# Transfers placed a step earlier in the sync queue, and a value projection written to PSUM with four edges innermost

### What does this kernel compute?

```python
h = jnp.maximum(_layernorm(x), 0.0)
def layer(x, src, tgt, edge_attr, ...):          # x is h here
    hn = _layernorm(x, ln1_g, ln1_b)
    q, k, v = (hn @ W + b for each of q, k, v).reshape(n, 2, 64)
    e = (edge_attr @ We).reshape(-1, 2, 64)
    kj = k[src] + e
    vj = v[src] + e
    alpha = jnp.sum(q[tgt] * kj, axis=-1) / math.sqrt(64)
    ex = jnp.exp(alpha - segment_max(alpha, tgt)[tgt])
    a = ex / (segment_sum(ex, tgt)[tgt] + 1e-08)
    agg = segment_sum(a[:, :, None] * vj, tgt)
    out = agg.reshape(n, 128) @ Wp + bp + x
    o = _layernorm(out, ln2_g, ln2_b)
    return gelu(o @ W1 + b1) @ W2 + b2 + out
return x + layer(h, ...)
```

### What does the change do?

The tables of SyncE's places are computed anew: most copies of gathered blocks and fetches of finished rows stand one or two steps earlier, and the first copy stands ahead of the loop. The scatter groups are listed explicitly; all but the last three blocks go in pairs, the last three alone. TensorE writes the values of four edges per partition so that in PSUM they lie side by side within each channel, where before each edge's 128 channels lay side by side. VectorE's multiply by the shares reads that bank in the order in which it lies and writes runs of four elements; before it wrote single elements eight apart.

```diff
+        ALONE = 3
+        groups = [(2 * p, 2) for p in range((B - ALONE) // 2)] + [(b, 1) for b in range(B - ALONE, B)]
+
+        def slot(i):
+            return (i + 1) % GR
+
+        def scattered_by(i):
+            return 16 * ET * sum(n for k, (_, n) in enumerate(groups[:i]) if slot(k) == slot(i))
...
-            def fetch_rows(p):
-                g, n = (p + 1) % GR, min(2 * p + 2, B) - 2 * p
-                sp.wait_ge(rows_stored, 16 * (2 * p + n))
-                if p >= GR:
-                    sp.wait_ge(scattered[g], 16 * 2 * ET * (p // GR))
+            def fetch_rows(i):
+                b, n = groups[i]
+                g = slot(i) * XT
+                sp.wait_ge(rows_stored, 16 * (b + n))
+                if i >= GR:
+                    sp.wait_ge(scattered[slot(i)], scattered_by(i))
                 else:
-                    sp.wait_ge(ends_stored, 16 * (NP - 2 + min((p + 1) // 2, 2)))
...
+                    sp.wait_ge(ends_stored, 16 * (NP - 2 + min((i + 1) // 2, 2)))
...
-            keep_at = {11 * (p - NODE_PAIRS) // 5: p for p in range(NODE_PAIRS, NP - 2)}
-            LAST = 11 * (NP - 2 - NODE_PAIRS) // 5
+            keep_at = {53 * (p - NODE_PAIRS) // 25 - 1: p for p in range(NODE_PAIRS, NP - 2)}
+            LAST = 53 * (NP - 2 - NODE_PAIRS) // 25 - 1
             keep_at.update({LAST: NP - 2, LAST + 1: NP - 1})
             fetch_at = {LAST - 1: (0,), LAST + 1: (1, 2), LAST + 2: (3,)}
-            for p in range(GR, NP):
-                at = min(max(LAST + 3 + 10 * (p - GR) // 9, 2 * p + 4), B + 1)
-                fetch_at[at] = fetch_at.get(at, ()) + (p,)
+            for i in range(GR, len(groups)):
+                at = max(LAST + 2 + 13 * (i - GR) // 12, sum(groups[i]) + 1)
+                fetch_at[at] = fetch_at.get(at, ()) + (i,)
+            keep_pair(keep_at.pop(-1))
...
-            for p in range(NP - 3):
-                scatter_rows(p)
+            for i in range(len(groups) - ALONE - 1):
+                scatter_rows(i)
...
                 for h in range(2):
                     if not first:
                         pe.wait_ge(wv_ready, 2 * b - 1 + h)
+                    v = v_ps[h][:, :].rearrange("p (c t) -> p t c", t=4)
                     for j in range(4):
-                        ins = pe.matmul(v_ps[h][:, j * P:(j + 1) * P],
+                        ins = pe.matmul(v[:, j, :],
                                         srcT[:, h, j * P:(j + 1) * P],
                                         wkv_s[:, 1, :], start=True, stop=True)
...
                     dve.tensor_tensor(
-                        weighted[:, :, 4 * h:4 * h + 4].rearrange("p (g c) t -> p t g c", g=H),
-                        v_ps[h][:, :].rearrange("p (t g c) -> p t g c", g=H, c=C),
-                        share[:, 4 * h:4 * h + 4, :].unsqueeze(3).broadcast_to([P, 4, H, C]),
+                        weighted[:, :, 4 * h:4 * h + 4].rearrange("p (g c) t -> p g c t", g=H),
+                        v_ps[h][:, :].rearrange("p (g c t) -> p g c t", g=H, c=C),
+                        share[:, 4 * h:4 * h + 4, :].rearrange("p t g -> p g t").unsqueeze(2)
+                        .broadcast_to([P, H, C, 4]),
                         ALU.mult).then_inc(wv_ready, 1)
```

More of the change, by code:

```diff
@@ L470, in _ @@
             load_ends(3, 1, 1)
-            def fetch_rows(p):
-                g, n = (p + 1) % GR, min(2 * p + 2, B) - 2 * p
-                sp.wait_ge(rows_stored, 16 * (2 * p + n))
-                if p >= GR:
-                    sp.wait_ge(scattered[g], 16 * 2 * ET * (p // GR))
-                else:
-                    sp.wait_ge(ends_stored, 16 * (NP - 2 + min((p + 1) // 2, 2)))
-                sp.dma_start(G[:, g * XT:g * XT + n * ET, :],
-                             edge_rows[:, 2 * p * ET:(2 * p + n) * ET, :]).then_inc(rows_in[g], 16)
-            keep_at = {11 * (p - NODE_PAIRS) // 5: p for p in range(NODE_PAIRS, NP - 2)}
-            LAST = 11 * (NP - 2 - NODE_PAIRS) // 5
+            def fetch_rows(i):
[4 more added lines that the diff above has]
+                    sp.wait_ge(scattered[slot(i)], scattered_by(i))
+                else:
+                    sp.wait_ge(ends_stored, 16 * (NP - 2 + min((i + 1) // 2, 2)))
+                sp.dma_start(G[:, g:g + n * ET, :], edge_rows[:, b * ET:(b + n) * ET, :])\
+                  .then_inc(rows_in[slot(i)], 16)
+            keep_at = {53 * (p - NODE_PAIRS) // 25 - 1: p for p in range(NODE_PAIRS, NP - 2)}
+            LAST = 53 * (NP - 2 - NODE_PAIRS) // 25 - 1
             keep_at.update({LAST: NP - 2, LAST + 1: NP - 1})
             fetch_at = {LAST - 1: (0,), LAST + 1: (1, 2), LAST + 2: (3,)}
-            for p in range(GR, NP):
-                at = min(max(LAST + 3 + 10 * (p - GR) // 9, 2 * p + 4), B + 1)
-                fetch_at[at] = fetch_at.get(at, ()) + (p,)
+            for i in range(GR, len(groups)):
+                at = max(LAST + 2 + 13 * (i - GR) // 12, sum(groups[i]) + 1)
+                fetch_at[at] = fetch_at.get(at, ()) + (i,)
+            keep_pair(keep_at.pop(-1))
             for s in range(B - 5):
                 step(s, s % 2, (s + 4) // 2, full=s + 3 < FULL_EA, rows=s >= 2)
-                for p in fetch_at.get(s, ()):
-                    fetch_rows(p)
+                for i in fetch_at.get(s, ()):
+                    fetch_rows(i)
                 if s in keep_at:
@@ L537, in _, with scatter_rows @@
             last_row = pool.to_reg(N - 1)
[L539 to L546, removed]
+            def scatter_rows(i):
+                b, n = groups[i]
+                g = slot(i)
+                pool.wait_ge(rows_in[g], 16 * (i // GR + 1))
+                for t in range(n * ET):
                     pool.indirect_dma_start(
-                        out, bass.IndirectOffsetOnAxis(ap=scati[:, j:j + 1], axis=0),
+                        out, bass.IndirectOffsetOnAxis(ap=scati[:, b * ET + t:b * ET + t + 1], axis=0),
                         G[:, g * XT + t, :], None, bounds_check=last_row, oob_is_err=False)\
                         .then_inc(scattered[g], 16)
-            for p in range(NP - 3):
-                scatter_rows(p)
+            for i in range(len(groups) - ALONE - 1):
+                scatter_rows(i)
             pool.wait_ge(state_stored[0], 16 * (B // 2 + 1))
@@ L564, in _ @@
                 .then_inc(f_in, 16)
-            for p in range(NP - 3, NP):
-                scatter_rows(p)
+            for i in range(len(groups) - ALONE - 1, len(groups)):
+                scatter_rows(i)
             pool.wait_ge(f_row, 1)
@@ L571, in _ @@
             for g in range(GR):
-                pool.wait_ge(scattered[g], 16 * ET * sum(pairs_size(p) for p in range((g - 1) % GR, NP, GR)))
+                pool.wait_ge(scattered[g], 16 * ET * sum(n for i, (_, n) in enumerate(groups)
+                                                         if slot(i) == g))
             pool.wait_ge(f_out, 16)
```

### What does the profiler show before the change?

The page is one execution under the profiler, slowest core; times in us unless marked ns, Lnnn a source line. Parts: engine busy times, 40 slices in busy tenths (PEclk is TensorE's granted clock), DMA queues, the critical chain, the costliest instruction groups (busy, mean ns, idle before and its releaser), DMA issues.

```text
span 1536.4 us, 26759 instructions
## 1 busy us (share of the span) xinstructions
PE 1195.8 (78%) x6932; PEld 912.0 (59%) x6932; DVE 1375.5 (90%) x5323; ACT 1110.1 (72%) x2805; POOL 1143.2 (74%) x1189
## 2 busy tenths in 40 slices
PE   1688777777788888898888887888888888888840
PEld 1355444444455587777766766766767777767620
DVE  7999999999998679989899999999999999998840
ACT  2787777777777567777777787787787887777520
POOL 7777777777777777777767777747777777777775
PEclk9998999898999868988999999899898999998855
DMA  6365555555553434444344444444444434442420
GB/s 151 99 177 163 163 163 163 164 155 167 140 157 112 133 106 137 151 136 143 117 149 151 150 154 153 146 160 154 135 135 135 135 121 134 136 148 93 130 65 14
DMA packets 101540, 210.99 MB, mean 137 GB/s; under 512 B 28594, under 2 KB 40855, under 8 KB 95275
## 3 DMA queue, kind: packets, MB, share of 16 engines
q1 hardware_dynamic: 63632, 174.95, 35.4%
q0 software_dynamic: 37840, 35.32, 9.6%
HBM read 110.55 MB, written 103.51 MB: 139 GB/s over the span
## 4 chain that ended last, share of the span: by engine, by line
DVE 30%; POOL 24%; PE 20%; issue 13%; ACT 11%; SPq 1%; DMA 1%; DVEq 0%; POOLq 0%
POOL out L547 24%; ACT DO L826 7%; DVE rec L1309 3%; PE hid_ps L619 3%; PE k_ps L619 3%; DVE yst L1169 2%; PE v_ps L627 2%; PE tp L603 2%; DVE xst L1153 2%; DVE DO L1085 2%; DVE z L1217 2%; DVE raw L1224 2%; PE q_ps L627 2%; DVE hid L1286 2%; ACT L835 2%
## 5 line engine op out<-in xcount | busy, mean ns | idle before, releaser
L547 POOL DMA_INDIRECT out<-G,scati x392 | 387.8, 989 | 133.8 <-issue 119.2
L524 POOL DMA_INDIRECT G<-in_x,srci x392 | 375.9, 959 | 128.9 <-issue 118.6
L524 POOL DMA_INDIRECT G<-in_x,dstg x392 | 375.1, 957 | 119.5 <-issue 119.5
L826 ACT ACTIVATE DO<-DX,dnm 128x64 f32<-128x64 f32 x800 | 195.7, 334 | 0.0
L1085 DVE SCALAR_TENSOR_TENSOR DO<-DO,drs,bp_b 128x64 f32<-128x64 f32 x800 | 165.8, 282 | 0.0
L681 PEld LDWEIGHTS tp<-wq_s,DO 65*128 65x128 f32 x784 | 115.4, 219 | 70.7 <-ACT DO L871 43.9
L681 PE MATMUL tp<-wq_s,DO 65*128 65x128 f32 x784 | 125.6, 310 | 30.0 <-ACT DO L871 30.0
L1309 DVE TENSOR_TENSOR_SCAN rec<-factors,hid 128x128 f32<-128x128 f32 x392 | 129.2, 401 | 5.5
L929 ACT ACTIVATE DO<-tp 128x512 f32<-128x512 f32 x49 | 29.3, 597 | 132.7 <-PE tp L744 132.7
L603 PE MATMUL tp<-ident,aug_s 128*97 128x128 f32 x392 | 76.9, 326 | 61.6 <-DVE aug_s L1182 57.7
L603 PE MATMUL tp<-ident,z 128*128 128x128 f32 x400 | 70.0, 310 | 65.7 <-DVE z L1118 65.7
(11 more groups left out here) (277 smaller groups left out, 3175.4 us busy)
## 6 DMA issues: line engine op xcount, KB each, us to landing
states<-rec SPq DMA_DIRECT2D x49, 528.0 KB, 3.6
X<-ends SPq DMA_DIRECT2D x49, 512.0 KB
DX<-in_x SPq DMA_DIRECT2D x48, 512.0 KB, 6.8
ends<-G SPq DMA_DIRECT2D x24, 1024.0 KB
out<-OUTS SPq DMA_DIRECT2D x96, 256.0 KB
XD<-ends SPq DMA_DIRECT2D x49, 256.0 KB
edge_rows<-OUTE SPq DMA_DIRECT2D x49, 256.0 KB
G<-edge_rows SPq DMA_DIRECT2D x24, 512.0 KB, 5.0
```

The costliest lines, as they stand in the source:

```text
L524: pool.indirect_dma_start(G[:, b % GR * XT + t, :], None, x, bass.IndirectOffsetOnAxis(ap=table[:, j:j + 1], axis=0))\
L547: pool.indirect_dma_start(out, bass.IndirectOffsetOnAxis(ap=scati[:, j:j + 1], axis=0), G[:, g * XT + t, :], None, bounds_check=last_row, ...
L826: ins = act.activation(DO[d % DR][:, t, :], DX[d % DR][:, t, :], ACT.Relu, bias=dnm[d % 2][:, t:t + 1])
```

### How fast was the old version?

| | kernel before |
|---|---|
| time, median of 3 | 1534.43 us |
| time of the profiled execution | 1538.17 us |
| its span | 1536.4 us |
| VectorE (DVE) busy | 1375.5 us, 90% |
| TensorE (PE) busy | 1195.8 us, 78% |
| GpSimd (POOL) busy | 1143.2 us, 74% |
| ScalarE (ACT) busy | 1110.1 us, 72% |
| chain that ended last | DVE 30%, POOL 24%, PE 20%, issue 13%, ACT 11% |
| L547, scatters of rows | 392, mean 989 ns |
| L524, gathers (two groups of 392) | 784, means 959 and 957 ns |
| L700, the values' matmuls, 128x128 | 784, mean 283 ns |

### What was expected?

GpSimd, closing the program, was taken as the bound: 1534.4 us less 14.6 us for fetched rows and 7.7 us for copies gives 1512 us, plus 1 us of remaining waiting: 1513 us, between 1508 and 1523.

### Faster or slower?

New time over old: 0.9883, so faster.

The changed kernel took 1515.73 us (median of 6 runs, 1513.55 to 1516.65), against 1535.27 us for the kernel before on the same chip (6 runs, 1528.98 to 1540.03). The ratio is 0.9883, with a 95% interval of 0.9856 to 0.9909: 1.2% faster. The profiled execution took 1516.65 us with a span of 1514.9 us, 21.5 us less than before.

The account below looks back on a forecast made before the run.

Parts of the forecast that it names:

- What bounds the kernel: At the kernel's end: GpSimd's back-to-back transfers, each about 0.97 us with 0.3 us of issue, set the time, not busier VectorE.
- The two waits vanish: GpSimd's waits for fetched rows (14.6 us) and for copies of gathered blocks (7.7 us) go through SyncE's earlier places.
- The gain on VectorE: VectorE's multiply in the edge steps falls from 1093 to about 680 ns, saving 0.8 us a step, up to 39 us.
- What is left of it at the end: At the gather of states: 10 to 20 us of the shorter multiply's saving remain for the last states, just enough.
- what the queue hands back: In SyncE's queue: waiting for gathers and scatters returns some of the up to 39 us saved over 49 steps.
- A pace near 19 us a step: In the edge steps: the gathers and scatters that SyncE's queue waits for set a pace near 19 us a step.
- Without any gain on VectorE: At the gather of states: edge steps stay as they were, GpSimd waits about 8 us, time about 1520 us.
- The way to a slower kernel: TensorE's spaced writes take twice 1.9 us, 49 steps lengthen about 2 us each, near 1590 us; chance of slower 0.05.

### Why was the prediction right, and which terms were off?

The main cause of the 19.5 us (1535.27 to 1515.73): GpSimd, whose transfers close the program one behind the other, lost two kinds of waits, 14.6 us for fetched rows and 7.7 us for copies of gathered blocks, and got one of 2.6 us for the last states. That is 19.7 us net. The profiled spans differ by 21.5 us; of the rest 2.2 us are GpSimd's transfers themselves, which took 1141.0 us instead of 1143.2, against 0.6 us more of issue, in one execution each.

In the kernel before, the chain that ended last shows where the 14.6 us came from: it runs through the edge steps to VectorE's output of a step's rows, through SyncE's stores and its fetch at 1031.85 us, and from there through GpSimd's scatters to the end. These are its pieces around the fetch (start, us, what):

```profile
1030.21 0.70 DVE OUTE L1329
1030.93 0.35 SPq L381
1031.38 0.37 SPq L387
1031.85 5.12 DMA G<-edge_rows
1037.23 0.97 POOL out L547
```

So there were two ways to an earlier fetch: an earlier place in SyncE's queue, and shorter edge steps. The change has both.

**What bounds the kernel.** The prediction held that VectorE, 90% busy, does not set the end, but GpSimd at 74% does, since each of its transfers of about 0.97 us has 0.3 us of issue behind it. This was right. After the change VectorE's busy time is 29.4 us shorter and the issue time of GpSimd is the same (358.0 us against 357.4). The two executions can be accounted for by GpSimd's rows alone. This is how such a page is read: an engine's busy share leaves out its issue gaps. Before the change the 1176 gathers and scatters are booked as 1138.8 us of busy time; with 357.4 us of issue they fill 1496 us of the span of 1536.4.

**The two waits vanish.** The prediction had SyncE's new places remove both. Right, and a little early: groups 1 and 2 were fetched at 981.85 us where 995 was forecast, because the shorter steps also move SyncE's steps; with the new places alone it was 992.25 us. That second effect was seen by the prediction only as a means against waiting at the end, and not as a rival way to the same gain. It is one. With only the new layout, and the old places, the kernel took 1513.87 us, ratio 0.9879 (0.982 to 0.9939), no slower than the whole change at 0.9883 (0.9856 to 0.9909): steps of 17.8 us instead of 18.6 brought the fetch of groups 1 and 2 forward from 1031.85 to 1013.02 us, and the two waits shrank to 0.8 us each. With only the new places it took 1523.35 us, ratio 0.9938. So the gains of the two halves, 1.2% and 0.6%, do not add: both remove the same two waits, and the layout alone does it without the new one. The prediction gave the layout only the part of keeping the last states ahead of GpSimd; the runs show that it brings the whole gain without the new places.

**The gain on VectorE.** Its multiply was to fall from 1093 to about 680 ns; it took 685 ns, and 36.2 us of busy time went. The reason was left open in the prediction, which spoke of the new layout as a whole. With TensorE writing as before, and only VectorE's order changed, it took 685 ns as well. The writes decide: runs of four elements instead of single elements eight apart. Reading one factor over and over for 64 channels is not the cost either, since a multiply of the same size that does so, and writes in a row, took 693 ns. The Trainium skill, in "SBUF — State Buffer", section "Door 1: The DMA port swizzle", says that SBUF works in lines of 16 bytes, that consecutive accesses to one line go at full bandwidth, and that each step to a new line costs; four fp32 elements fill a line. The 1093 and 685 ns here agree.

**What is left of it at the end: the step that missed.** The prediction put the gain of the shorter multiply at up to 39 us over 49 steps, expected SyncE's queue to hand part back and 10 to 20 us to be left by the last states, with 1 us of waiting. With the new layout and the old places the last states did leave 35.5 us earlier (1453.55 to 1418.04 us). With the whole change only 6.4 us were left (1453.55 to 1447.15 us), and GpSimd waited 2.6 us. The mis-sized term is what the queue hands back. Most of it went in the thirteen steps from the states of step 24 to those of step 37: 256.6 us with the whole change, 234.0 (994.74 to 1228.69 us) with the new layout alone. SyncE stood before each fetch there, some 17 us at most, until GpSimd had done the 16 scatters that free the place, and all loads of the next step stood behind it. VectorE then waited for X 11 times, 25.8 us in that part. A pace near 19 us a step was forecast. It fits the spacing of the fetches, 12 distances of 20.6 us in 13 steps, but the thirteen steps took 19.7 us each, and the ten from 26 to 36, with a fetch in each, 20.6 us (205.73 us in all). With the fetches two steps later ten steps took 180.28 us, the last states left at 1419.39 us and the wait was gone, though SyncE still stood up to 13.1 us before a fetch. The time was 1514.20 us, which can't be told from the whole change's.

**Without any gain on VectorE** about 1520 us were forecast; with only the new places the kernel took 1523.35 us. The mechanism was the one named, a wait for the last states, but 10.8 us long where about 8 were forecast.

**The way to a slower kernel**, TensorE's spaced writes taking twice their 1.9 us a step, did not come: the values' matmuls, writing elements 16 bytes apart, took 283 ns before and after, and sixteen in a row 1.95 us. The Trainium skill, in "SBUF — State Buffer", section "Door 1: The DMA port swizzle", says of PSUM that any access pattern with gaps slows matmuls down significantly. These fp32 matmuls of 128 columns show nothing of it, and the measurement decides here.

### What carries over to other kernels?

Where an engine works through a fixed number of transfers and closes the program, add its issue gaps to its busy time, then list its few waits that are not issue: they are all that a change elsewhere can win, and two changes that remove the same wait do not add. A transfer in an in-order queue that must wait for a free buffer holds up everything behind it. Short stalls cost nothing while the loads behind run ahead of their use, as the 13.1 us here did; stalls of 17 us at step after step set the pace. So place such a fetch where the buffer is free or nearly so. For a strided write try first whether the order of the loop gives runs within the output, before the producer is changed: here that alone gave the whole of VectorE's gain, and a time of 1514.57 us in one run.

### What did the runs show of the hardware?

- VectorE reads PSUM with four fp32 elements 128 apart for each channel as fast as in a row: 685 ns for 128x512 both ways. Writing to SBUF, single fp32 elements 32 bytes apart cost 1093 ns, and runs of four 685 ns.
- TensorE writes fp32 results 16 bytes apart in PSUM as fast as in a row: 283 ns for 128 columns, 1.95 us for sixteen matmuls in a row.
- With the loads held up in the queue the granted clock was lower: 0.86 of full speed over ten steps at 20.6 us, where TensorE stood idle for 34.7 us, and 0.94 over ten steps at 18.0 us with the same matmuls, where it stood idle for 24.8. Both are a mix of the two levels of 1.2 and 2.4 GHz.
